# A K and V projection in one pass, a second activation buffer for the expert stage, and no zero fill of its accumulators

## The chip, the cores and the metric

The program runs on all 8 cores of one Trainium2 chip. Every core computes one batch row on its own, with no traffic between cores. The metric is device time in microseconds (us) of the slowest core.

## The reference

For each batch row (4096 tokens, 1024 features), in order: attention with rotary scaling on Q and K and a decay mask after the softmax, a residual with layer norm, a top-2 mixture of 8 experts evaluated densely (every expert is computed for every token and weighted by its gate, zero for six of eight), and again a residual with layer norm.

```python
Q = _xpos(X @ W_Q)
K = _xpos(X @ W_K, downscale=True)
V = X @ W_V
p_attn = softmax(Q @ K.T) * D            # D = 0.9 ** |n - m|
x = _layernorm(x + p_attn @ V)
logits = x @ router_w + router_b
topk_scores, topk_idx = top_k(logits, 2)
combine = softmax(topk_scores) @ one_hot(topk_idx)
for w1, b1, w2, b2, c in experts:        # 8 of them, 1024 -> 4096 -> 1024
    h = relu(x @ w1 + b1)
    acc = acc + (h @ w2 + b2) * c[..., None]
x = _layernorm(x + acc)
```

## The kernel before

The program is written as one list of instructions for each engine; a small scheduler (`Sched.emit`) derives the semaphore waits from the names that an instruction reads and writes. Each engine works through its list in the order written, and so do the two queues that issue DMAs: SP (`sync`) and POOL (`gpsimd`). Weights and activations are loaded by POOL where they are cast from f32 to bf16, by SP elsewhere. All matmuls are bf16 with 512 columns unless said otherwise, and `mm` (L277) emits every one.

**Stage 0** makes K (transposed, rotated, in `kt_s`) and V (in `v_s`), which stay in SBUF.
- K loop: 8 slabs `tb` of 512 tokens, in each 4 pairs `pr` of feature blocks, so 32 steps `idx`. A step has 16 matmuls into the two halves of `psA`, two ScalarE copies of these halves to `kf_s` (L317), and six VectorE operations on `kf_s` and a cos/sin tile `cs_s` (L324, L326, L329, L331, L333, L336; scratch areas t1 to t4 in `kf_s`). `cs_s` has two slots, each filled by two SP loads of 256 KB (`ck`, then `sk`); both write the same name, so the second is issued only when the first has landed, and the first only when the step two before has read its slot. The slab `xsl` has two slots too; the next load into a slot starts when the matmuls that read it are done.
- V loop: the V weights are loaded over the K weights in `w0_s` when the K matmuls are done, the 8 slabs are loaded a second time, and 32 token blocks `tc` have 16 matmuls each, in turn into `psA2` and `psB`, and one VectorE cast to `v_s` (L358).
- A barrier `PH_BAR0` on TensorE, VectorE and ScalarE, then the load of the Q weights over the same memory.

**Phase A** is attention for 32 query tiles. It writes the normed activations to DRAM twice: `x2k` (by token, semaphore `x2kw`) and `x2t` (transposed, `x2tw`). A barrier `PH_BARA` follows.

**Phase B** is the router and the experts, in 4 blocks `s_` of 1024 tokens. A block goes:
1. SP loads `x2ts_s` (2 MB, the block's `x2t`, one buffer) and `x2ks_s` (2 MB, read only by the layer norm at the block's end).
2. Router: for each of 8 token tiles 8 matmuls of 8 columns into `psC`, then on VectorE the addition of the bias (`lg_s`, L664, which frees `psC`) and eleven small operations with one ScalarE exponential, which end in the gates `c_s` (L701).
3. VectorE fills the 8 accumulators `acc_s` with zeros (L704).
4. 32 groups `(e_, g)`. At `g == 0`, SP has loaded one 4 KB row of `b2` to `b2r_s`; two f32 matmuls spread it over the partitions through `psC`, each copied to `b2b_s` by VectorE (L735). Then 128 matmuls `w1g` x `x2ts_s` into `psA`/`psA2` with a ScalarE relu (L752), and 128 matmuls `h` x `w2g` into `psB`, added to `acc_s` with the gate as a factor (L773; at `g == 0` first L767, which adds gate times `b2b_s`). POOL loads the weights of the next group, 2 MB for each of `w1g` and `w2g`.
5. Layer norm of the 8 tiles (`ln_chain`, L780 and L545 to L565), on VectorE and ScalarE in turn, each tile ending in an SP store of `outst_s`.

SP's list is strictly in this order: the store of a block's last tile stands ahead of the next block's `x2ts_s`, `x2ks_s` and first `b2r_s`.

Of the kernel before, what the change touches and what calls it, by code (L numbers as in the profile page):

```python
# [152 lines left out]
def build(taps=()):  # L153
# [120 lines left out]
    def mm(out, lhsT, rhs, start, stop, reads=(), writes=(), waits=(), inc=False):  # L274
# [20 lines left out]
    for tb in range(8):  # L295
        xslab_dma(tb % 2, tb)
        for pr in range(4):
            idx = tb * 4 + pr
            csl = idx % 2
            dma("sync", f"cs{csl}", cs_s[csl][:, 0:512],  # L300
                ck_d[pr * 128:(pr + 1) * 128, tb * 512:(tb + 1) * 512],
                writes=[f"cs{csl}"])
            dma("sync", f"cs{csl}", cs_s[csl][:, 512:1024],
                sk_d[pr * 128:(pr + 1) * 128, tb * 512:(tb + 1) * 512],
                writes=[f"cs{csl}"])
            for half, do in ((0, pr), (1, pr + 4)):
# [12 lines left out]
            ke, ko = kf_s[:, 0:512], kf_s[:, 512:1024]
            t1, t2 = kf_s[:, 1024:1536], kf_s[:, 1536:2048]  # L320
            t3, t4 = kf_s[:, 2048:2560], kf_s[:, 2560:3072]
# [11 lines left out]
            S.emit("vector", lambda e, o=t4, a=ke, b=St: e.tensor_mul(o, a, b),  # L333
                   reads=["kf.e0", f"cs{csl}"], writes=["kf.t4"])
            S.emit("vector", lambda e, o=kt_s[pr + 4][:, colr], a=t3, b=t4:
                   e.tensor_add(o, a, b),  # L336
                   reads=["kf.t3", "kf.t4"], writes=[f"kt{pr + 4}"])
    M["k_done_V"] = S.mark("V")

    dma("gpsimd", "gw", w0_s[:].rearrange("p (c n) -> p c n", n=D),  # L340
        wv_d.rearrange("(c p) n -> p c n", p=128), writes=["w0"])
    for tb in range(8):
        xslab_dma(tb % 2, tb)
        for tc4 in range(4):
            tc = tb * 4 + tc4
            pk = "psA2" if tc % 2 == 0 else "psB"
            ps = psA2 if tc % 2 == 0 else psB
            for di in range(DC):
                lhsT = xsl_s[tb % 2][:, di * 512 + tc4 * 128: di * 512 + tc4 * 128 + 128]
                for nb in range(2):  # L350
                    mm(ps[:, nb * 512:(nb + 1) * 512], lhsT,
                       w0_s[:, di * D + nb * 512: di * D + (nb + 1) * 512],
                       start=(di == 0), stop=(di == DC - 1),
                       reads=["w0", f"xsl{tb % 2}"],
                       writes=[f"{pk}.0", f"{pk}.1"] if nb == 0 and di == 0 else
                              [f"{pk}.{nb}"],
                       inc=(di == DC - 1 and nb == 1))
            S.emit("vector", lambda e, o=v_s[tc][:], i=ps[:]: e.tensor_copy(o, i),  # L358
                   reads=[f"{pk}.0", f"{pk}.1"], writes=[f"v{tc}"])
    M["ph0_T"] = S.mark("T")  # L360
    M["ph0_V"] = S.mark("V")
    M["ph0_S"] = S.mark("S")
    PH_BAR0 = [("T", M["ph0_T"]), ("V", M["ph0_V"]), ("S", M["ph0_S"])]

# [233 lines left out]
    for t in range(NQ + 1):  # L598
# [25 lines left out]
        if 2 <= t + 1 < NQ:  # L624
# [18 lines left out]
    NGI = len(gseq)  # L643

    for s_ in range(NS):
        dma("sync", "x2ts", x2ts_s[:].rearrange("p (c n) -> p c n", n=SUP),
            x2t_d.rearrange("(c p) n -> p c n", p=128)[:, :, s_ * SUP:(s_ + 1) * SUP],
            reads=["d.x2t"] if False else (),
            writes=["x2ts"],
            waits=PH_BARA + [("x2tw", S.mark("x2tw"))])  # L650
        dma("sync", "x2ks", x2ks_s[:].rearrange("p (c n) -> p c n", n=D),
# [4 lines left out]
        for tcl in range(NT):  # L656
            for di in range(DC):
                mm(psC[:, 0:NE],
                   x2ts_s[:, di * SUP + tcl * 128: di * SUP + tcl * 128 + 128],
                   rwb_s[:, di * NE:(di + 1) * NE],  # L660
                   start=(di == 0), stop=(di == DC - 1),
                   reads=["x2ts", "rwb"], writes=["psC"], inc=(di == DC - 1))
            S.emit("vector", lambda e, o=lg_s[:], a=psC[:, 0:NE], b=rbb_s[:]:
# [34 lines left out]
            S.emit("vector",  # L698
                   lambda e, o=c_s[:, tcl * NE:(tcl + 1) * NE], i=oh2_s[:], s=g2,
                          b=oh1_s[:]:  # L700
                   e.scalar_tensor_tensor(o, i, s, b, op0=ALU.mult, op1=ALU.add),  # L701
                   reads=["oh2", "s1.6", "oh1"], writes=[f"c.{tcl}"])
        for tcl in range(NT):
            S.emit("vector", lambda e, o=acc_s[tcl][:]: e.memset(o, 0.0),  # L704
                   writes=[f"acc{tcl}"],
                   waits=PH_BARA if s_ == 0 else ())

        for ei, (e_, g) in enumerate(gseq):
# [29 lines left out]
            for fc in range(8):  # L738
                ps, pk = hp[fc % 2]
                for di in range(DC):  # L740
                    lhsT = w1g_s[slot][:, di * 1024 + fc * 128: di * 1024 + fc * 128 + 128]
                    for nb in range(2):
                        mm(ps[:, nb * 512:(nb + 1) * 512], lhsT,
                           x2ts_s[:, di * SUP + nb * 512: di * SUP + (nb + 1) * 512],
                           start=(di == 0), stop=(di == DC - 1),
                           reads=[f"w1g{slot}", "x2ts"],
                           writes=[f"{pk}.0", f"{pk}.1"] if (di == 0 and nb == 0) else
# [7 lines left out]
            for tcl in range(8):  # L755
                for nb in range(2):
                    for fc in range(8):
# [5 lines left out]
                           inc=(fc == 7))  # L763
                ccol = c_s[:, tcl * NE + e_: tcl * NE + e_ + 1]
                if g == 0:
                    S.emit("vector", lambda e, o=acc_s[tcl][:], i=b2b_s[:], s=ccol:
                           e.scalar_tensor_tensor(o, i, s, o, op0=ALU.mult, op1=ALU.add),  # L767
                           reads=["b2b", f"c.{tcl}", f"acc{tcl}"], writes=[f"acc{tcl}"])
                for nb in range(2):
# [3 lines left out]
                           e.scalar_tensor_tensor(o, i, s, o, op0=ALU.mult, op1=ALU.add),  # L773
                           reads=[f"psB.{nb}", f"c.{tcl}", f"acc{tcl}"],
                           writes=[f"acc{tcl}"])
# [71 lines left out]
```

How the kernel before makes its waits and increments, by code:

```python
                def _(e):  # L801
                    for ws, fn, incs in steps:
                        for s, v in ws:
                            e.wait_ge(sems[s], v)
                        inst = fn(e)
                        for s, v in incs:
                            inst.then_inc(sems[s], v)
```

## Time and profile before

| | us |
|---|---|
| Two runs of the kernel | 8884.29 and 9996.79 |
| Their median | 9440.54 |
| The profiled execution | 8884.29 |
| Its span on the slowest core (core 5) | 8882.7 |
| Span of the other cores | 8862.5 to 8877.3 |
| TensorE busy | 8216.1 (92%) |
| VectorE busy | 2780.8 (31%) |
| ScalarE busy | 1546.2 (17%) |
| Work of the DMA engines | mean 76 GB/s |

The span runs from the first to the last instruction of the slowest core. A line `L277` is a line of the kernel. In a timeline row the first number is the start, the second the duration, and the brackets hold the idle time of the engine before it and what ended it.

### The profile page before, as it was taken

Reading aid. Unit: us, or ns where it says so; the run is one execution under the profiler, and the core shown is the slowest. Engines: PE = TensorE matmul, PEld = TensorE weight load, DVE = VectorE, ACT = ScalarE, POOL = GpSimd, SP = SyncE. Lnnn points to the kernel's source line nnn. Section 1 sums busy time; section 2 is a strip of 40 time slices with the busy share of each in tenths; the row PEclk is TensorE's granted clock in tenths of the full one; section 3 lists DMA queues with packets and bytes.
Section 4 is the critical chain, followed back from the end, with each engine's and each line's share of the span. In section 5 each row is a group of like instructions: output and inputs, shape, how many; then the busy total and the mean of one; then the engine's idle time right before and its main releaser. Section 6 shows DMA issues by size and latency. Waiting matters only on the chain.

```text
span 8882.7 us, 99335 instructions; the slowest of 8 cores (8862.5 to 8882.7 us)
## 1 busy us (share of the span) xinstructions
PE 8216.1 (92%) x39164; PEld 3741.8 (42%) x39164; DVE 2780.8 (31%) x4818; ACT 1546.2 (17%) x2197; POOL 269.6 (3%) x312
## 2 busy tenths in 40 slices
PE   5788859999999969999999699999999699999997
PEld 2344434444444424444444344444444244444443
DVE  5366652222222242222222322222222322222223
ACT  1033321111111111111111111111111111111111
POOL 0000000000000000000000000000000000000000
PEclk8899989999999979999999899999999799999998
DMA  6433344344444434443444434444444344444442
GB/s 123 77 73 68 73 94 74 71 74 76 76 76 74 73 82 76 76 74 71 74 76 76 95 65 71 74 76 76 76 74 72 82 76 76 73 73 74 76 76 48
DMA packets 419847, 676.15 MB, mean 76 GB/s; under 512 B 76065, under 2 KB 125346, under 8 KB 419394
## 3 DMA queue, kind: packets, MB, share of 16 engines
q0 software_dynamic: 320320, 568.36, 36.7%
q1 hardware_dynamic: 99074, 101.44, 3.7%
q8 instruction: 322, 5.28, 0.2%
q14 instruction: 131, 1.07, 0.0%
HBM read 1204.56 MB, written 33.55 MB: 139 GB/s over the span
## 4 chain that ended last, share of the span: by engine, by line
PE 88%; DVE 5%; DMA 2%; issue 2%; ACT 1%; DVEq 0%; ACTq 0%; POOL 0%; SPq 0%; POOLq 0%
PE psA L277 46%; PE psB L277 41%; PE psC L277 1%; DMA xsl<-xt 1%; DMA x2ts_s<-x2t_s 1%; DMA cs<-sk 0%; ACT exp_s L471 0%; ACT outst L565 0%; DVE v_s L780 0%; DMA cs<-ck 0%; DVE acc L704 0%; DVE qt_s L434 0%; DVE bst_s L545 0%; DVE rsc_s L428 0%; DVE bst_s L548 0%
## 5 line engine op out<-in xcount | busy, mean ns | idle before, releaser
L277 PE MATMUL psA<-x2ts_s,w1g 128*128 128x512 bf16 x16384 | 3621.4, 384 | 0.0
L277 PE MATMUL psB<-w2g,h 128*128 128x512 bf16 x16384 | 3558.8, 379 | 0.1
L773 DVE SCALAR_TENSOR_TENSOR acc<-psB,c_s,acc 128x512 f32<-128x512 f32 x2048 | 1537.4, 751 | 5294.6 <-PE psB L277 5269.8
L277 PEld LDWEIGHTS psA<-x2ts_s,w1g 128*128 128x128 bf16 x16384 | 1616.3, 99 | 2009.0 <-issue 120.6
L277 PEld LDWEIGHTS psB<-w2g,h 128*128 128x128 bf16 x16384 | 1599.1, 98 | 1938.9 <-issue 46.9
L752 ACT ACTIVATE h<-psA,b_s 128x1024 bf16<-128x1024 f32 x1024 | 1140.9, 1114 | 6040.9 <-PE psA L277 6040.9
L277 PE MATMUL psA<-kt,qt_s 128*128 128x512 bf16 x2048 | 465.2, 383 | 39.0 <-DVE qt_s L434 25.6
L767 DVE SCALAR_TENSOR_TENSOR acc<-b2b_s,c_s,acc 128x1024 f32<-128x1024 f32 x256 | 326.8, 1277 | 3.4
L277 PEld LDWEIGHTS psA<-kt,qt_s 128*128 128x128 bf16 x2048 | 197.7, 98 | 291.2 <-issue 75.6
L277 PE MATMUL psC<-rwb_s,x2ts_s 128*128 128x8 bf16 x256 | 11.3, 168 | 264.4 <-DMA x2ts_s<-x2t_s 193.5
L271 POOL DMA_DIRECT2D w1g<-w x128 | 111.9, 875 | 3958.4 <-PE psA L277 3866.1
L462 DVE TENSOR_REDUCE mq_s<-psA 128x1 f32<-128x1024 f32 x128 | 156.7, 1225 | 208.5 <-PE psA L277 208.1
L277 PE MATMUL psA<-xsl,w_s 128*128 128x512 bf16 x512 | 130.4, 416 | 97.6 <-ACT kf_s L317 58.2
L271 POOL DMA_DIRECT2D w2g<-w x128 | 111.9, 874 | 3380.4 <-PE psB L277 3353.0
L471 ACT ACTIVATE exp_s<-psA,mq_s 128x1024 bf16<-128x1024 f32 x128 | 142.1, 1110 | 179.2 <-DVE mq_s L462 107.0
L277 PE MATMUL psC<-b2r,ones_s 1*128 1x512 f32 x128 | 87.0, 764 | 78.9 <-DVE b2b_s L735 67.0
L277 PE MATMUL psB<-xq,wqb_s 128*128 128x128 bf16 x2048 | 122.2, 221 | 23.2 <-DMA xq<-xt 23.2
L277 PE MATMUL psB<-v,pt 128*128 128x512 bf16 x424 | 125.0, 459 | 19.8 <-ACT pt L528 16.8
L277 PEld LDWEIGHTS psB<-xq,wqb_s 128*128 128x128 bf16 x2048 | 119.6, 99 | 31.0 <-issue 23.7
L277 PEld LDWEIGHTS psA<-xsl,w_s 128*128 128x128 bf16 x512 | 52.0, 105 | 175.5 <-issue 130.1
L277 PEld LDWEIGHTS psC<-rwb_s,x2ts_s 128*128 128x128 bf16 x256 | 9.5, 104 | 267.7 <-issue 267.7
L556 ACT ACTIVATE s_s<-s_s 128x1 f32<-128x1 f32 x64 | 13.0, 203 | 484.6 <-DVE s_s L554 484.6
(76 smaller groups left out, 1475.7 us busy)
## 6 DMA issues: line engine op xcount, KB each, us to landing
w1g<-w POOLq DMA_DIRECT2D x128, 2048.0 KB, 13.2
w2g<-w POOLq DMA_DIRECT2D x128, 2048.0 KB, 13.1
xsl<-xt POOLq DMA_DIRECT2D x16, 1024.0 KB, 10.3
xr<-xtok SPq DMA_DIRECT2D x32, 512.0 KB, 4.1
out<-outst SPq DMA_DIRECT2D x32, 512.0 KB, 2.7
cs<-ck SPq DMA_DIRECT2D x32, 256.0 KB, 3.3
cs<-sk SPq DMA_DIRECT2D x32, 256.0 KB, 2.9
cqs<-cq SPq DMA_DIRECT2D x32, 256.0 KB, 3.8
```

Of the source, the lines that this page charges most:

```text
L271: return S.emit(eng, lambda e, o=out, i=in_: e.dma_start(out=o, in_=i), reads=reads, writes=writes, waits=waits, dma_sem=sem)
L277: e.matmul(o, l, r, start=st, stop=sp),
L462: e.reduce_max(o, i, axis=AX, negate=True),
L471: e.activation(o, i, AF.Exp, bias=b, accum_out=z),
L556: S.emit("scalar", lambda e, o=lnv, i=vep: e.activation(o, i, AF.Ln), reads=["s1.13"], writes=["s1.10"])
L752: e.activation(o, i, AF.Relu, bias=b),
L767: e.scalar_tensor_tensor(o, i, s, o, op0=ALU.mult, op1=ALU.add),
L773: e.scalar_tensor_tensor(o, i, s, o, op0=ALU.mult, op1=ALU.add),
```

## The change

Three things.

1. Stage 0: `w0_s` is twice as large and holds the K and the V weights side by side, both loaded at the start. The V loop is gone; in each step `idx` of the K loop the 16 V matmuls of token block `tc = idx` (and their cast on VectorE) stand behind the K matmuls and their copies and ahead of the six rotation operations. The slabs are loaded once. The scratch areas t3 and t4 are gone, t1 and t2 are used twice.
2. Phase B: `x2ts_s` has two buffers. The load for block `s_ + 1` is issued at the head of block `s_`, ahead of that block's `x2ks_s`. `c_s` has two buffers. `PH_BARA` now also waits for the stores of `x2k` and `x2t`.
3. The zero fill (L704) is gone; the first operation on an accumulator, at `e_ == 0, g == 0`, writes gate times `b2b_s` instead of adding it.

```diff
-    w0_s = Z.sb("w0_s", [128, DC * D], BF16)
+    w0_s = Z.sb("w0_s", [128, 2 * DC * D], BF16)
-    kf_s = Z.sb("kf_s", [128, 3072], F32)
+    kf_s = Z.sb("kf_s", [128, 2048], F32)
-    x2ts_s = Z.sb("x2ts_s", [128, DC * SUP], BF16)
+    x2ts_s = [Z.sb(f"x2ts{i}", [128, DC * SUP], BF16) for i in range(2)]
-    c_s = Z.sb("c_s", [128, NT * NE], F32)
+    c_s = [Z.sb(f"c_s{i}", [128, NT * NE], F32) for i in range(2)]
...
+    dma("gpsimd", "gwv", w0_s[:, DC * D:2 * DC * D].rearrange("p (c n) -> p c n", n=D),
+        wv_d.rearrange("(c p) n -> p c n", p=128), writes=["w0v"])
...
+            tc = idx
+            tc4 = pr
+            pk = "psA2" if tc % 2 == 0 else "psB"
+            ps = psA2 if tc % 2 == 0 else psB
+            for di in range(DC):
+                lhsT = xsl_s[tb % 2][:, di * 512 + tc4 * 128: di * 512 + tc4 * 128 + 128]
+                for nb in range(2):
+                    mm(ps[:, nb * 512:(nb + 1) * 512], lhsT,
+                       w0_s[:, DC * D + di * D + nb * 512:
+                            DC * D + di * D + (nb + 1) * 512],
...
+            S.emit("vector", lambda e, o=v_s[tc][:], i=ps[:]: e.tensor_copy(o, i),
+                   reads=[f"{pk}.0", f"{pk}.1"], writes=[f"v{tc}"])
...
-            S.emit("vector", lambda e, o=t3, a=ko, b=Ct: e.tensor_mul(o, a, b),
-                   reads=["kf.e1", f"cs{csl}"], writes=["kf.t3"])
...
+            S.emit("vector", lambda e, o=t1, a=ko, b=Ct: e.tensor_mul(o, a, b),
+                   reads=["kf.e1", f"cs{csl}"], writes=["kf.t1"])
...
-    dma("gpsimd", "gw", w0_s[:].rearrange("p (c n) -> p c n", n=D),
-        wv_d.rearrange("(c p) n -> p c n", p=128), writes=["w0"])
-    for tb in range(8):
-        xslab_dma(tb % 2, tb)
-        for tc4 in range(4):
...
     PH_BARA = [("T", M["phA_T"]), ("V", M["phA_V"]), ("S", M["phA_S"]),
-               ("tapw", S.mark("tapw"))]
+               ("tapw", S.mark("tapw")), ("x2kw", S.mark("x2kw")),
+               ("x2tw", S.mark("x2tw"))]
...
+    def x2ts_load(s_):
+        sl = s_ % 2
+        dma("sync", f"x2tsl{sl}", x2ts_s[sl][:].rearrange("p (c n) -> p c n", n=SUP),
+            x2t_d.rearrange("(c p) n -> p c n", p=128)[:, :, s_ * SUP:(s_ + 1) * SUP],
+            writes=[f"x2ts{sl}"],
+            waits=PH_BARA + [("x2tw", S.mark("x2tw"))])
+
+    x2ts_load(0)
     for s_ in range(NS):
...
+        if s_ + 1 < NS:
+            x2ts_load(s_ + 1)
         dma("sync", "x2ks", x2ks_s[:].rearrange("p (c n) -> p c n", n=D),
...
-        for tcl in range(NT):
-            S.emit("vector", lambda e, o=acc_s[tcl][:]: e.memset(o, 0.0),
-                   writes=[f"acc{tcl}"],
-                   waits=PH_BARA if s_ == 0 else ())
...
-                if g == 0:
+                if g == 0 and e_ == 0:
+                    S.emit("vector", lambda e, o=acc_s[tcl][:], i=b2b_s[:], s=ccol:
+                           e.tensor_scalar(o, i, s, None, op0=ALU.mult),
+                           reads=["b2b", f"c{par}.{tcl}"], writes=[f"acc{tcl}"],
+                           waits=PH_BARA if s_ == 0 else ())
+                elif g == 0:
```

## Rows read from the trace of the kernel before

**Rows 1.** Busy time by stretch, core 5: stretch, length, PE, PEld, DVE, ACT, POOL, PEclk, DMA

```profile
39.40:229.00 189.60, 130.36 (x512) 51.98 (x512) 120.94 (x186) 36.33 (x65) 5.68 (x7) 0.87 0.52 116
229.00:253.70 24.70, 0.00 (x0) 0.03 (x1) 3.88 (x6) 0.00 (x0) 2.19 (x3) 0.56 1.03 154
253.70:368.50 114.80, 113.42 (x512) 50.65 (x512) 39.19 (x32) 0.00 (x0) 5.26 (x6) 0.98 0.41 61
...
1254.00:1320.90 66.90, 6.89 (x69) 3.40 (x70) 23.41 (x105) 2.26 (x12) 3.50 (x4) 0.50 1.01 192
1320.90:3130.30 1809.40, 1802.74 (x8221) 808.06 (x8220) 471.01 (x590) 285.22 (x256) 55.08 (x63) 0.99 0.41 74
3130.30:3222.60 92.30, 6.99 (x70) 3.42 (x70) 48.26 (x154) 14.78 (x32) 0.87 (x1) 0.52 0.39 114
```

**Rows 2.** Waits of TensorE, whole run: total us, times, longest us

```profile
PE psC L277 <- DMA x2ts_s<-x2t_s: 193.5, 4, 54.5
...
PE psA L277 <- DMA xsl<-xt: 65.1, 2, 39.4
...
PE psA L277 <- ACT kf_s L317: 58.2, 24, 9.4
```

**Rows 3.** Timeline of stage 0: its first matmuls

```profile
39.39 9.46 PE L277 MATMUL psA<-xsl,w_s 128*128 128x512 bf16 x32 [39.39 <-DMA xsl<-xt]
```

**Rows 4.** Timeline of stage 0: one step's rotation on VectorE

```profile
224.44 0.69 DVE L324 TENSOR_TENSOR kf_s<-kf_s,cs 128x512 f32<-128x512 f32 x1
...
225.84 0.69 DVE L329 TENSOR_TENSOR kt<-kf_s 128x512 bf16<-128x512 f32 x1
226.45 0.68 DVE L331 TENSOR_TENSOR kf_s<-kf_s,cs 128x512 f32<-128x512 f32 x1
227.05 0.69 DVE L333 TENSOR_TENSOR kf_s<-kf_s,cs 128x512 f32<-128x512 f32 x1
...
227.84 0.69 DVE L336 TENSOR_TENSOR kt<-kf_s 128x512 bf16<-128x512 f32 x1
```

**Rows 5.** Timeline of stage 0: the last two casts and the first load behind the barrier

```profile
363.77 1.23 DVE L358 CAST v<-psA 128x1024 bf16<-128x1024 f32 x1 [2.23 <-PE psA L277]
367.23 1.23 DVE L358 CAST v<-psB 128x1024 bf16<-128x1024 f32 x1 [2.23 <-PE psB L277]
368.53 0.38 SPq L271 DMA_DIRECT2D cqs<-cq  x1
```

**Rows 6.** DMA issues: queue, count, size, us to landing; cs beside an xsl load

```profile
w_s<-wv POOLq DMA_DIRECT2D x1, 2048.0 KB, 18.4
...
cs<-ck SPq DMA_DIRECT2D x1, 256.0 KB, 8.6
...
cs<-sk SPq DMA_DIRECT2D x1, 256.0 KB, 5.0
...
w_s<-wk POOLq DMA_DIRECT2D x1, 2048.0 KB, 25.6
```

**Rows 7.** Timeline between the first and the second block of phase B

```profile
3174.16 0.16 DVE L561 SCALAR_TENSOR_TENSOR s_s<-mv_s,s_s 128x1 f32<-128x1 f32 x1 [0.69 <-ACT s_s L558]
...
3185.27 0.17 DVE L664 TENSOR_TENSOR lg_s<-psC,rbb_s 128x8 f32<-128x8 f32 x1 [10.95 <-PE psC L277]
...
3211.46 0.91 DVE L704 MEMSET acc<- 128x1024 f32 x1 [0.16 <-issue]
...
3219.80 0.63 DVE L735 COPY b2b_s<-psC 128x512 f32<-128x512 f32 x1
```

**Rows 8.** Timeline ahead of the first block: the x2ks load, the first b2 matmul

```profile
1257.85 1.01 SPq L271 DMA_DIRECT2D x2ks_s<-x2k_s  x1
...
1306.90 2.04 PE L277 MATMUL psC<-b2r,ones_s 1*128 1x512 f32 x2 [3.07 <-DVE s_s L670]
```

**Rows 9.** DMA issues at that place: us from issue to landing

```profile
x2ks_s<-x2k_s SPq DMA_DIRECT2D x1, 2048.0 KB, 46.3
```

**Rows 10.** Tile x2ts_s, its four loads (the longest is block 1's)

```profile
DMA to landing us min/median/max: 8.4/8.4/25.7
```

More of the change, by code:

```diff
@@ L318, in build @@
                        reads=[f"psA.{half}"], writes=[f"kf.e{half}"])
+            tc = idx
[8 more added lines that the diff above has]
+                            DC * D + di * D + (nb + 1) * 512],
+                       start=(di == 0), stop=(di == DC - 1),
+                       reads=["w0v", f"xsl{tb % 2}"],
+                       writes=[f"{pk}.0", f"{pk}.1"] if nb == 0 and di == 0 else
+                              [f"{pk}.{nb}"],
+                       inc=(di == DC - 1 and nb == 1))
+            S.emit("vector", lambda e, o=v_s[tc][:], i=ps[:]: e.tensor_copy(o, i),
+                   reads=[f"{pk}.0", f"{pk}.1"], writes=[f"v{tc}"])
             ke, ko = kf_s[:, 0:512], kf_s[:, 512:1024]
             t1, t2 = kf_s[:, 1024:1536], kf_s[:, 1536:2048]
-            t3, t4 = kf_s[:, 2048:2560], kf_s[:, 2560:3072]
             Ct, St = cs_s[csl][:, 0:512], cs_s[csl][:, 512:1024]
@@ L330, in build @@
                    reads=["kf.t1", "kf.t2"], writes=[f"kt{pr}"])
-            S.emit("vector", lambda e, o=t3, a=ko, b=Ct: e.tensor_mul(o, a, b),
-                   reads=["kf.e1", f"cs{csl}"], writes=["kf.t3"])
-            S.emit("vector", lambda e, o=t4, a=ke, b=St: e.tensor_mul(o, a, b),
-                   reads=["kf.e0", f"cs{csl}"], writes=["kf.t4"])
-            S.emit("vector", lambda e, o=kt_s[pr + 4][:, colr], a=t3, b=t4:
-                   e.tensor_add(o, a, b),
-                   reads=["kf.t3", "kf.t4"], writes=[f"kt{pr + 4}"])
-    M["k_done_V"] = S.mark("V")
-    dma("gpsimd", "gw", w0_s[:].rearrange("p (c n) -> p c n", n=D),
-        wv_d.rearrange("(c p) n -> p c n", p=128), writes=["w0"])
-    for tb in range(8):
-        xslab_dma(tb % 2, tb)
-        for tc4 in range(4):
[L345 to L359, printed above, removed]
+            S.emit("vector", lambda e, o=t1, a=ko, b=Ct: e.tensor_mul(o, a, b),
+                   reads=["kf.e1", f"cs{csl}"], writes=["kf.t1"])
+            S.emit("vector", lambda e, o=t2, a=ke, b=St: e.tensor_mul(o, a, b),
+                   reads=["kf.e0", f"cs{csl}"], writes=["kf.t2"])
+            S.emit("vector", lambda e, o=kt_s[pr + 4][:, colr], a=t1, b=t2:
+                   e.tensor_add(o, a, b),
+                   reads=["kf.t1", "kf.t2"], writes=[f"kt{pr + 4}"])
     M["ph0_T"] = S.mark("T")
@@ L362, in build @@
     M["ph0_S"] = S.mark("S")
+    M["k_done_V"] = S.mark("V")
     PH_BAR0 = [("T", M["ph0_T"]), ("V", M["ph0_V"]), ("S", M["ph0_S"])]
@@ L643, in build @@
     NGI = len(gseq)
-    for s_ in range(NS):
[L646 to L650, printed above, removed]
+    def x2ts_load(s_):
[5 more added lines that the diff above has]
+    x2ts_load(0)
+    for s_ in range(NS):
+        par = s_ % 2
+        xk = f"x2ts{par}"
+        x2t = x2ts_s[par]
+        cc = c_s[par]
+        if s_ + 1 < NS:
+            x2ts_load(s_ + 1)
         dma("sync", "x2ks", x2ks_s[:].rearrange("p (c n) -> p c n", n=D),
@@ L658, in build @@
                 mm(psC[:, 0:NE],
-                   x2ts_s[:, di * SUP + tcl * 128: di * SUP + tcl * 128 + 128],
+                   x2t[:, di * SUP + tcl * 128: di * SUP + tcl * 128 + 128],
                    rwb_s[:, di * NE:(di + 1) * NE],
                    start=(di == 0), stop=(di == DC - 1),
-                   reads=["x2ts", "rwb"], writes=["psC"], inc=(di == DC - 1))
+                   reads=[xk, "rwb"], writes=["psC"], inc=(di == DC - 1))
             S.emit("vector", lambda e, o=lg_s[:], a=psC[:, 0:NE], b=rbb_s[:]:
@@ L743, in build @@
                         mm(ps[:, nb * 512:(nb + 1) * 512], lhsT,
-                           x2ts_s[:, di * SUP + nb * 512: di * SUP + (nb + 1) * 512],
+                           x2t[:, di * SUP + nb * 512: di * SUP + (nb + 1) * 512],
                            start=(di == 0), stop=(di == DC - 1),
-                           reads=[f"w1g{slot}", "x2ts"],
+                           reads=[f"w1g{slot}", xk],
                            writes=[f"{pk}.0", f"{pk}.1"] if (di == 0 and nb == 0) else
@@ L763, in build @@
                            inc=(fc == 7))
-                ccol = c_s[:, tcl * NE + e_: tcl * NE + e_ + 1]
-                if g == 0:
+                ccol = cc[:, tcl * NE + e_: tcl * NE + e_ + 1]
+                if g == 0 and e_ == 0:
[4 more added lines that the diff above has]
+                elif g == 0:
                     S.emit("vector", lambda e, o=acc_s[tcl][:], i=b2b_s[:], s=ccol:
                            e.scalar_tensor_tensor(o, i, s, o, op0=ALU.mult, op1=ALU.add),
-                           reads=["b2b", f"c.{tcl}", f"acc{tcl}"], writes=[f"acc{tcl}"])
+                           reads=["b2b", f"c{par}.{tcl}", f"acc{tcl}"],
+                           writes=[f"acc{tcl}"])
                 for nb in range(2):
@@ L773, in build @@
                            e.scalar_tensor_tensor(o, i, s, o, op0=ALU.mult, op1=ALU.add),
-                           reads=[f"psB.{nb}", f"c.{tcl}", f"acc{tcl}"],
+                           reads=[f"psB.{nb}", f"c{par}.{tcl}", f"acc{tcl}"],
                            writes=[f"acc{tcl}"])
```

5 lines of the change are left out of this document (3 added, 2 removed).

## The prediction

> **What bounds the kernel now.** I read the busy time by stretch first, then TensorE's waits, then the timeline around each place that the diff touches. The stretches show a kernel bound by TensorE [rows 1]: a block of phase B takes 1809.4 us with TensorE busy for 1802.7 at a granted clock of 0.99, and there are four. Nothing in the change shortens that. What can be saved is where TensorE stands still. In the K stretch it is busy for 130.4 of 189.6 us, then idle for 24.7, while the V stretch is nearly full. Between two blocks it does 7 us of work in 92.3. The waits name the causes [rows 2]: 58.2 us for the copies to `kf_s`, 65.1 for slabs (the start and the V loop's start), 193.5 for `x2ts_s` at the heads of the four blocks. The question is how much of each goes, because a wait is named after the release that came last, and another may stand just behind it.
>
> **Stage 0.** In the kernel before it runs from the first matmul at 39.39 to the first load behind the barrier at 368.53, 329.1 us [rows 3, 5].
>
> TensorE's work in the new loop: a group of 16 matmuls takes 3.46 us (two casts, one per group, start that far apart [rows 5]), so a step with 32 takes 6.91, and 32 steps 221.1. The first 32 matmuls took 9.46 us cold [rows 3], 2.6 more than 6.91; the start stays cold, so this is added.
>
> Does TensorE wait inside a step? Count from the end of V(i). The cast comes 0.3 us later and takes 1.2. Then come the six rotation operations of step i, which now stand behind it on VectorE. Before, from L324 to L333, the last that reads `kf_s` and `cs_s`, are 2.6 us plus 0.7 [rows 4]. The shared t1 adds a dependency where L331 followed L329 by 0.61; a dependent pair stands about 0.8 apart, so 0.2 more. `kf_s` is free at 1.5 + 3.3 + 0.2 = 5.0, the first copy of K(i+1) frees its half of `psA` at 5.7, and K(i+2) wants it at 6.91. So the loop runs at TensorE's pace with about 1.2 us to spare, and the 58.2 us of waits go: VectorE's work per step (1.2 + 4.1 + 0.2 = 5.5 us) is below 6.91. This is also the cover that hides the rotation and the casts.
>
> The spare is thin, so the cos/sin loads matter. A slot is released at about 5.0 and must be full for the rotation of step i+2, at 2 x 6.91 + 1.5 = 15.3, and TensorE stalls from 16.5. That leaves 11.5 us for a pair. Beside a slab load a `ck` took 8.6 and a `sk` 5.0 [rows 6], 13.6 in sequence: 2.1 late. Slab loads occur beside the loop in 6 of the 8 slabs (two are loaded ahead), so the stall is between 0 and 6 x 2.1 = 13. A slab load now starts only once in 27.6 us, so most pairs are clear of it; I take 5.
>
> The end: before, the barrier came one cast behind the last matmul. Now rotation follows the cast: 0.3 + 1.2 + 4.1 + 0.2 = 5.8 us. Sum: 221.1 + 2.6 + 5 + 5.8 = 234.5 against 329.1, a gain of 94.6.
>
> The start: the V weights are now in POOL's queue ahead of the first slab, and the first matmul waits for that slab. The same load took 18.4 us at its old place, the K weights 25.6 at the start [rows 6]; the first had nothing ahead, so I take 18.4, with 8.4 (a load of the same 2 MB in SBUF with nothing beside it [rows 10]) and 25.6 as bounds. The Trainium skill, "DMA: Bandwidth & Descriptors" (Where 436 GB/s comes from), gives about 358 GB/s from HBM for one core; by an estimate from it, the 4.19 MB of f32 weights would take 11.7 us and the sum would be 6.7 us lower. Row and page differ (4.19 MB in 18.4 us is 228 GB/s), and the row decides. Stage 0 net: 94.6 - 18.4 = **76.2 us gained**.
>
> **Heads of blocks 2 to 4.** TensorE waits 54.5 us at each for `x2ts_s`. Most of that is not the load. The last matmul is at 3130, and VectorE is in the layer norm of the old block until 3174.3 (L561); SP's load stands behind the last store; the router's first addition L664 is at 3185.27 [rows 7]. With the second buffer the router's first tile is computed at once. But its addition stands behind the whole layer norm in VectorE's list, and the next router tile waits for `psC`, which that addition frees. So the wait becomes one for L664, which runs at 3174.4: the gain is 3185.3 - 3174.4 = 10.9 us. The router keeps its pace (VectorE sets it). Then the eight zero fills go, on the path because TensorE waits for the `b2b_s` copy behind them: 3219.8 - 3211.46 = 8.3 us [rows 7]. Together 19.2, three times: **57.6 us gained**. The first `b2` row still has two 2 MB loads ahead of it on SP, as before; at 8.4 us each [rows 10], from the issue behind the last store at 3176, it lands by 3193, while its matmul now wants it at about 3197. That is hidden, by 4 us.
>
> **Head of block 1.** Here the four first weight loads (8 MB) run beside SP's, the DMA engines are at 1.01 of their time, and the granted clock is 0.50 [rows 1]. The first load on SP took 25.7 us [rows 10], so it landed at about 1283.1; the second landed at 1257.85 + 46.3 = 1304.2, 21.1 us later [rows 8, 9]. The first `b2` row is behind it, and its matmul ran at 1306.90: just in time. The change puts a third 2 MB load (block 2's) ahead of `x2ks_s`, and so ahead of that row. It lands near 1304.2 + 21.1 = 1325.3. From the row to the first expert matmul are 2.0 (the f32 pair [rows 8]), 0.1 and 2.8 (copy and second pair, 3219.80 to 3222.6 [rows 1, 7]), together 4.9: start at 1330.2 against 1320.9, **9.3 us lost**, although the zero fills go here too. Bounds: the load costs 8.4 (when the weights are through) to 25.7 [rows 10]: 3.4 gained to 13.9 lost; if the row doesn't queue behind, 8.3 gained. POOL's weights now also wait about 2 us for the last store; they have 50 us of cover or more.
>
> At no cost: the first accumulation (one operation for one, while TensorE runs 27 us of `w1g` matmuls), the second `c_s`, the prefetch inside a block (2 MB in 1809 us with DMA at 0.41).
>
> **The sum.** 76.2 + 57.6 - 9.3 = 124.5 us off 8884.3: **8760 us**, 1.4% less. The median of 9440.54 is the middle of 8884.29 and 9996.79 and describes neither; the forecast is against the first.
>
> **Rivals.**
> - *The whole head wait goes.* If the router didn't stand behind the layer norm, a head would cost only the router: L664 near 3131 and the rest unchanged but for the zero fills, 54 + 8.3 = 62 us saved three times, 8632 us. The order of VectorE's list speaks against it: L664 is emitted behind all of `ln_chain`.
> - *The b2 row isn't held up in block 1.* Then 17.6 us less: 8742. That it came within 3 us of `x2ks_s` before speaks against; no row shows its landing itself. The skill's page "DMA: Bandwidth & Descriptors" (Queues, rings and completion order) has each engine take its ring in order, but adds that a load on one engine says nothing of the other 15, so the row might be ahead by part of a load. The landings of [rows 9, 10] agree with the order and don't show the rest.
> - *The cos/sin loads set the pace of stage 0.* If every pair took 13.6, two steps would take 13.6 + 3.5 (rotation to release), a step 8.55: 32 x 1.64 = 52 more in place of the 5, 8807. It decides from a pair of 10.3 us. Half as many slab loads speak against.
> - *Slower than before: the expert blocks lose pace.* `w1g`, `w2g`, `h` and `x2ts_s` all move in SBUF, and the granted clock might settle lower. 124.5 / 4 = 31 us per block, 1.7% of 1809.4, eats the gain; at 3% the time is 8760 + 217 = 8977, and slower by over 2% (9062) needs 4.2%. Blocks 1 and 2 before are alike, with `psA` and `psB` reading different buffers, and the clock is 0.99 [rows 1], so nothing points there.
>
> **How the numbers follow.** Chances: the forecast 0.60, `b2` not held up 0.20, cos/sin bound 0.08, whole wait gone 0.04, blocks slower 0.08 (half of it by over 2%). The bounds: all low (no stall -5, start -10, block 1 -17.6) give 8727; all high (+8, +7.2, +4.6) give 8780. With the cos/sin rival half way, and the 0.3% by which the cores' own spans differ, the range is 8722 to 8802; it leaves out some 2 in 10. A 2% change, about what a measurement of this kernel can tell from none, is 178 us, more than the sum: faster by over 2% only by the first rival, 0.04; slower by over 2% 0.04; within 2% 0.92.
>
> **What would show it.** Stage 0: first matmul near 58, barrier near 292, no second idle stretch, TensorE waiting for `kf_s` under 13 us in all. Heads 2 to 4: waits named after L664 instead of `x2ts_s`, and 73 us between blocks instead of 92.3. Head 1: the first `b2` matmul near 1325 - 76 = 1249. I am wrong if the first slab lands much after 65, if the rotation holds up `psA`, or if a block is longer than 1815.

## The result and the profile after

The changed kernel takes 0.9844 times the time of the kernel before, 95% interval 0.9811 to 0.9877: about 1.6% less. The profiled execution took 8739.63 us (span 8737.9 on core 1, the other cores 8718.0 to 8735.9) against 8884.29 before; 8760 was forecast. In many executions of either kernel one die or both had a lower granted clock (0.80 to 0.95 instead of 0.96 to 0.97), so the medians over all executions, 9145.4 after (outside the forecast range of 8722 to 8802, which has no term for such a clock) and 9942.76 before, mix two things, and all that follows reads executions, or single stretches and cores, at the full clock.

Core 5, the slowest before, by stretch: length, PE, PEld, DVE, ACT, POOL, PEclk, DMA share, GB/s. It is the view of [rows 1].

```profile
51.30:278.80 227.50, 224.19 (x1024) 100.31 (x1024) 158.80 (x218) 35.74 (x65) 5.24 (x6) 1.00 0.43 99
...
1173.00:1238.50 65.50, 6.83 (x68) 3.37 (x68) 16.18 (x97) 2.48 (x14) 3.50 (x4) 0.50 0.97 201
1238.50:3047.00 1808.50, 1801.89 (x8229) 808.55 (x8228) 466.77 (x590) 285.24 (x256) 55.08 (x63) 0.99 0.42 75
3047.00:3119.50 72.50, 6.91 (x65) 3.20 (x63) 41.03 (x147) 14.78 (x32) 0.88 (x1) 0.52 0.49 145
```

The K stretch, the hole behind it and the V stretch, 329.1 us from [rows 3] to [rows 5], have become one stretch in which TensorE works 224.2 of 227.5 us, at a granted clock of 1.00 (0.87 in the K stretch before). An expert block is what it was, 1808.5 us against 1809.4. The head of a later block went from 92.3 to 72.5 us.

TensorE's waits on the same core, the view of [rows 2]: total, times, longest.

```profile
PE psC L277 <- DVE lg_s L671: 209.6, 31, 44.0
...
PE psC L277 <- DVE b2b_s L738: 32.1, 32, 1.6
...
PE psC L277 <- DMA b2r<-b: 20.6, 1, 20.6
PE psC L277 <- DMA x2ts<-x2t_s: 20.2, 1, 20.2
...
PE psA L277 <- ACT kf_s L319: 2.7, 5, 0.9
```

`kf_s` fell from 58.2 to 2.7 us. `x2ts` is waited for once, not four times. In its place stand 44.0 us for the router's first addition (L671, which was L664) at each later head, and a wait that no row of before has: 20.6 us for a 4 KB row of `b2`.

The head of block 2, timeline of TensorE (start, duration, and in brackets the idle time before and its releaser):

```profile
3046.75 0.34 PE L277 MATMUL psC<-rwb_s,x2ts 128*128 128x8 bf16 x8
3091.11 0.35 PE L277 MATMUL psC<-rwb_s,x2ts 128*128 128x8 bf16 x8 [44.01 <-DVE lg_s L671]
...
3113.61 2.04 PE L277 MATMUL psC<-b2r,ones_s 1*128 1x512 f32 x2 [2.93 <-DVE lg_s L671]
3117.20 2.04 PE L277 MATMUL psC<-b2r,ones_s 1*128 1x512 f32 x2 [1.55 <-DVE b2b_s L738]
3119.18 3.17 PE L277 MATMUL psA<-x2ts,w1g 128*128 128x512 bf16 x7
```

and VectorE at the same place, the counterpart of the first rows of [rows 7]:

```profile
3090.69 0.16 DVE L558 SCALAR_TENSOR_TENSOR s_s<-mv_s,s_s 128x1 f32<-128x1 f32 x1 [0.69 <-ACT s_s L555]
3090.79 0.17 DVE L671 TENSOR_TENSOR lg_s<-psC,rbb_s 128x8 f32<-128x8 f32 x1
```

The first router tile runs at once, and then TensorE stands until VectorE has ended the last tile of the layer norm: the addition comes 0.1 us behind it, where it came 11.1 us behind it in [rows 7].

Head of block 1, the SP queue and then TensorE (before: [rows 8]):

```profile
1176.81 1.00 SPq L271 DMA_DIRECT2D x2ts<-x2t_s  x2
1177.84 8.66 SPq L271 DMA_DIRECT2D x2ks_s<-x2k_s  x1
1186.54 52.40 SPq L271 DMA_DIRECT2D b2r<-b  x3
```

```profile
1212.66 0.36 PE L277 MATMUL psC<-rwb_s,x2ts 128*128 128x8 bf16 x8 [2.82 <-DVE lg_s L671]
1233.57 2.04 PE L277 MATMUL psC<-b2r,ones_s 1*128 1x512 f32 x2 [20.56 <-DMA b2r<-b]
1236.55 2.04 PE L277 MATMUL psC<-b2r,ones_s 1*128 1x512 f32 x2 [0.94 <-DVE b2b_s L738]
1238.53 1.89 PE L277 MATMUL psA<-x2ts,w1g 128*128 128x512 bf16 x4
```

Since core 5 reached the last landmark 13 us behind the cores' mean before and only 5 behind it now, the change is best measured on four landmarks, each a mean over the cores (us from the span's start):

| landmark | before | after | difference | forecast |
|---|---|---|---|---|
| first K matmul | 37.6 | 50.7 | +13.1 | +18.4 |
| first Q matmul | 380.7 | 304.3 | -76.4 | -76.2 |
| first `w1g` matmul | 1310.0 | 1231.3 | -78.7 | -66.9 |
| last `w1g` matmul | 8793.5 | 8652.5 | -141.0 | -124.5 |

So stage 0 gave 76.4, the head of block 1 another 2.3 (9.3 lost was forecast), and the three later heads 62.3, or 20.8 each (19.2 was forecast).

### The profile page after: what moved, and what is told of

It reads as the page before. It is cut to its first block, busy times and chain, and to the rows that moved or that the text cites. A ratio compares the mean times of both kernels' runs of the same rounds, so it can differ in the third digit from the quotient of the medians.

```text
span 8737.9 us, 99338 instructions; the slowest of 8 cores (8718.0 to 8737.9 us)
## 1 busy us (share of the span) xinstructions
PE 8192.7 (94%) x39164; PEld 3738.4 (43%) x39164; DVE 2733.0 (31%) x4786; ACT 1546.9 (18%) x2197; POOL 262.6 (3%) x304
## 4 chain that ended last, share of the span: by engine, by line
PE 89%; DVE 5%; issue 2%; DMA 2%; ACT 1%; DVEq 0%; SPq 0%; POOL 0%; ACTq 0%; POOLq 0%
PE psA L277 47%; PE psB L277 41%; PE psC L277 1%; DMA b2r<-b 1%; DMA xsl<-xt 1%; ACT exp_s L468 0%; DVE v_s L789 0%; ACT outst L562 0%; DMA cs<-sk 0%; DVE qt_s L431 0%; DVE bst_s L542 0%; DVE rsc_s L425 0%; DVE bst_s L545 0%; DVE b2b_s L738 0%; DMA xq<-xt 0%
## 5 line engine op out<-in xcount | busy, mean ns | idle before, releaser
L277 PE MATMUL psA<-x2ts,w1g 128*128 128x512 bf16 x16384 | 3621.9, 384 | 0.0
L277 PEld LDWEIGHTS psA<-x2ts,w1g 128*128 128x128 bf16 x16384 | 1615.6, 99 | 2007.4 <-issue 118.7
L775 DVE SCALAR_TENSOR_TENSOR acc<-b2b_s,c_s,acc 128x1024 f32<-128x1024 f32 x224 | 285.9, 1276 | 2.9
## 6 DMA issues: line engine op xcount, KB each, us to landing
w2g<-w POOLq DMA_DIRECT2D x128, 2048.0 KB, 13.1
xsl<-xt POOLq DMA_DIRECT2D x8, 1024.0 KB, 11.7
```

What stands on the lines that cost most here:

```text
L277: e.matmul(o, l, r, start=st, stop=sp),
```

## The experiments

Below, "Q", "expert" and "last" are the last three landmarks. Where a die is named, the means over its four cores are compared with the same cores of before: die 0 (cores 0 to 3) 378.1, 1307.8, 8791.6; die 1 383.3, 1312.2, 8795.5.

### Each part alone

**p1_merge**, the kernel before with the merged K and V loop only:

```diff
-    w0_s = Z.sb("w0_s", [128, DC * D], BF16)
+    w0_s = Z.sb("w0_s", [128, 2 * DC * D], BF16)
...
+            tc = idx
...
+            S.emit("vector", lambda e, o=v_s[tc][:], i=ps[:]: e.tensor_copy(o, i),
```

> The kernel before with the merged stage 0 alone. If the gains of the parts simply add: first matmul near 50 us (the V weights in front of the first slab cost about 12), the first Q matmul about 83 us earlier than in the kernel before, block heads unchanged (92 us each), span near 8801. If the gain of stage 0 is partly given back further on (attention or block 1 waiting longer for memory), the first expert matmul is less than 75 us earlier and the span above 8815.

Die 1: Q 308.0, expert 1237.9, last 8721.1, which is -75.3, -74.3 and -74.4; spans 8791.9 to 8804.8. What stage 0 gains passes undiminished through attention and all four blocks. TensorE waits for `kf_s` at most 7.2 us in all on a core of this die.

**p2_buffers**, the kernel before with the two buffers of `x2ts_s` and `c_s`, the new order on SP and the longer barrier; the zero fills stay:

```diff
-    x2ts_s = Z.sb("x2ts_s", [128, DC * SUP], BF16)
+    x2ts_s = [Z.sb(f"x2ts{i}", [128, DC * SUP], BF16) for i in range(2)]
...
-               ("tapw", S.mark("tapw"))]
+               ("tapw", S.mark("tapw")), ("x2kw", S.mark("x2kw")),
+               ("x2tw", S.mark("x2tw"))]
...
+        if s_ + 1 < NS:
+            x2ts_load(s_ + 1)
```

> The kernel before with the two buffers of x2ts_s and c_s, the longer barrier and the new order of SP's loads; stage 0 and the zero fills as before. My theory (vector list holds the router): TensorE waits about 44 us at the heads 2 to 4 for the router's first addition, each head is 81 us instead of 92, so 33 less; in block 1 the first b2 row lands near 57 us behind the barrier and the zero fills lie in its shadow, so about 1 less. Span near 8850. If the load were the whole wait, a head would be about 38 us and the span near 8720.

Die 0: 379.6, 1307.3, 8756.2. Q to expert is 2.0 us shorter, the three heads give 34.9 (11.6 each; 10.9 was forecast for this part). TensorE's waits (core 0):

```profile
PE psC L277 <- DVE lg_s L674: 209.7, 31, 44.0
...
PE psC L277 <- DVE b2b_s L746: 58.1, 32, 10.3
...
PE psC L277 <- DMA b2r<-b: 19.5, 1, 19.5
```

The new wait for the `b2` row belongs to this part, and so does the new name of the head wait.

**p3_nofill**, the kernel before without the zero fill:

```diff
-        for tcl in range(NT):
-            S.emit("vector", lambda e, o=acc_s[tcl][:]: e.memset(o, 0.0),
...
+                if g == 0 and e_ == 0:
+                    S.emit("vector", lambda e, o=acc_s[tcl][:], i=b2b_s[:], s=ccol:
+                           e.tensor_scalar(o, i, s, None, op0=ALU.mult),
```

> The kernel before without the zero fills alone. My theory: each of the four heads loses the eight fills, 8.3 us each, 33 in all, span near 8850; the wait for the b2b_s copy falls from 67 to about 34 us. If the fills were hidden behind another wait (the b2 row in block 1), that head gains nothing: near 8858.

Die 1: 379.2, 1301.2, 8760.1. Of the 35.4 us by the last landmark, 4.1 were there before Q, where nothing differs from before, so they are no gain of this part; 6.9 lie at block 1 and 24.4 at the later heads, 8.1 each (8.3 was forecast). The wait for `b2b_s` fell to 32.5 us, longest 1.6.

The later heads add up to within 3 us: 34.9 + 24.4 = 59.3 against 62.3 measured for the whole change. Block 1 does not: 2.0 + 6.9 against 2.3. There the fills ran while TensorE waited for the row, so once part 2 is in, taking them away gives nothing.

### The b2 row of block 1

**q1_row_first**, the changed kernel with the loads for the next `x2ts` and for `x2ks_s` moved behind the first `b2` row on SP:

```diff
-        if s_ + 1 < NS:
-            x2ts_load(s_ + 1)
-        dma("sync", "x2ks", x2ks_s[:].rearrange("p (c n) -> p c n", n=D),
...
+                if ei == 0:
+                    if s_ + 1 < NS:
+                        x2ts_load(s_ + 1)
+                    dma("sync", "x2ks", x2ks_s[:].rearrange("p (c n) -> p c n", n=D),
```

> The changed kernel with SP's loads of the next x2ts_s and of x2ks_s moved behind the first b2 row of each block. My theory (the row stands in the ring behind two loads in block 1): the 20.5 us wait for the b2 row goes, the first expert matmul follows the router at once, about 17 us earlier, span near 8722. If the row is late because the memory is busy with the weights, whatever stands in front of it, nothing moves: 8739.

Of this run the head of block 1 alone is read (core 5):

```profile
1204.38 0.35 PE L277 MATMUL psC<-rwb_s,x2ts 128*128 128x8 bf16 x8 [2.82 <-DVE lg_s L664]
1207.77 2.04 PE L277 MATMUL psC<-b2r,ones_s 1*128 1x512 f32 x2 [3.04 <-DVE s_s L670]
1211.63 2.04 PE L277 MATMUL psC<-b2r,ones_s 1*128 1x512 f32 x2 [1.82 <-DVE b2b_s L738]
1213.61 2.74 PE L277 MATMUL psA<-x2ts,w1g 128*128 128x512 bf16 x6
```

The row's matmul now stands 3.4 us behind the last router tile instead of 20.9. Core 5 by itself overstates the gain (Q to expert 908.0 us instead of 931.3): over cores 2 to 5 the stretch takes 911.3 us in the mean, against 926.9 on the same cores of the changed kernel, 15.5 less, and d3 below, which has the row ahead of the large loads as well, gives 15.3 over all cores. The waits say the same: 19.6 us for the row in the mean over the cores became 3.0, and 0.9 came back at the second half of the row. The row was held by the large loads ahead of it in its queue: that is shown. The Trainium skill, "DMA: Bandwidth & Descriptors" (Queues, rings and completion order), has each engine take its ring in order; the trace agrees: 20.6 us of waiting on core 5 with the three loads ahead, none for the row without the last two of them.

**q4_hold_weights**, q1 and the first expert weights held until the first `x2ts` has landed:

```diff
-                wg_dma(e_, g, 0, waits=PH_BARA)
+                wg_dma(e_, g, 0, waits=PH_BARA + [("x2tsl0", S.mark("x2tsl0"))])
```

> The changed kernel with the b2 row ahead of SP's large loads (as in the run with the row first) and the first four weight loads held until the first x2ts_s has landed. In the changed kernel the weights start 0.5 us behind x2ts_s, which lands in 16 us; in the kernel before they start ahead of it and it takes 25.7. If what x2ts_s pays is contention with the weights, it lands in 9 to 10 us now, the router and the first expert matmul follow 6 us earlier than with the row first alone, and the first weights are there in time (10 + 13 us against 36): about 23 us in all, span near 8716. If the first expert matmul then waits for w1g, the hold costs more than it gives.

Die 0: 303.3, 1209.7, 8630.5, against 303.2, 1230.4 and 8653.1 for that die of the changed kernel: 20.8 us at block 1, 22.6 at the end. q1 alone gave 15.5 there, so the hold adds some 5 us, where 6 were expected. They lie in the load of `x2ts`. The first router matmul on core 5, where the wait was 20.2 us:

```profile
1191.53 0.35 PE L277 MATMUL psC<-rwb_s,x2ts 128*128 128x8 bf16 x8 [15.27 <-DMA x2ts<-x2t_s]
```

Over the cores this wait was 16.5 to 21.0 us and is now 12.4 to 15.3. TensorE waited for none of the held weights.

### The start

**q3_wv_behind_slab**, the changed kernel with the V weights loaded behind the first slab:

```diff
-    dma("gpsimd", "gwv", w0_s[:, DC * D:2 * DC * D].rearrange("p (c n) -> p c n", n=D),
-        wv_d.rearrange("(c p) n -> p c n", p=128), writes=["w0v"])
...
+        if tb == 0:
+            dma("gpsimd", "gwv",
```

> The changed kernel with the load of the V weights moved behind the first slab in POOL's queue. If POOL's loads land one after the other: first matmul back at 34 to 39 us, V(0) waits for its weights until about 50, where the first K matmul is now, so V(0) starts 6 us earlier than in the changed kernel, span near 8733. If loads share the engines instead, the first matmul comes at 45 or later and nothing is gained.

A miss: 8743.44 us, Q at 305.5 (304.3 without). TensorE's start on core 5:

```profile
39.84 5.19 PE L277 MATMUL psA<-xsl,w_s 128*128 128x512 bf16 x16 [39.84 <-DMA xsl<-xt]
51.47 6.18 PE L277 MATMUL psA<-w_s,xsl 128*128 128x512 bf16 x16 [6.45 <-DMA w_s<-wv]
57.49 3.62 PE L277 MATMUL psA<-xsl,w_s 128*128 128x512 bf16 x16
```

K starts 11.5 us earlier, but V of the first token block waits for the same bytes. The second group is slow once more, 6.18 us at a granted clock of 0.57, where in the changed kernel it takes 3.62 at 1.00 and only the first was slow:

```profile
51.34 5.83 PE L277 MATMUL psA<-xsl,w_s 128*128 128x512 bf16 x16 [51.34 <-DMA xsl<-xt]
57.00 3.62 PE L277 MATMUL psA<-w_s,xsl 128*128 128x512 bf16 x16
```

The next K group starts at 57.49, and in the changed kernel at 60.46: of the 11.5 us 3.0 are left, and at Q, where the cores of this run spread from 298.7 to 311.9, none. Both orders are bound by K weights, V weights and slab together: the last of the three is there at 51.5 us here and at 51.3 in the changed kernel.

### What stands behind the head wait

The prediction's first rival was that the whole head wait goes. It did not, by VectorE's order. The next kernels take the obstacles away one after the other.

**d1_router_ahead**, the router of block `s_ + 1` emitted ahead of the layer norm of block `s_`:

```diff
+        if s_ + 1 < NS:
+            for tcl in range(NT):
+                router_tile(s_ + 1, tcl)
+
         for tcl in range(NT):
             S.emit("vector",
```

> The changed kernel with the router of block s+1 emitted between the last expert group of block s and its layer norm. My theory: a head lasts as long as the chain on VectorE (26 us router, 44 us layer norm, 3 us b2b_s copies), in whatever order: the router's wait for its first addition shrinks from 44 to about 1 us, the wait for the first b2b_s copy grows to about 45, the head stays at 73 us, span 8739. If the router's place behind the layer norm were the cause by itself, the head would shrink to under 50 us and the span to 8670.

A miss. Of this run only the head, in which TensorE is idle, is read (core 1): it took 90.7 us, not 73. TensorE waited 64.9 us for the `b2` row, and SP's queue says why:

```profile
3306.07 39.29 SPq L271 DMA_DIRECT2D out<-outst  x8
3345.52 0.38 SPq L271 DMA_DIRECT2D x2ts<-x2t_s  x1
3346.05 0.86 SPq L271 DMA_DIRECT2D x2ks_s<-x2k_s  x1
3347.01 18.15 SPq L271 DMA_DIRECT2D b2r<-b  x3
```

The row stands behind the eight stores, which follow the layer norm. With the router moved the layer norm also ends later, so the row does too.

**d2_router_inside**, each router tile inside a `w1g` step of the last group but one:

```diff
+                if ei == NGI - 2 and s_ + 1 < NS:
+                    router_tile(s_ + 1, fc)
```

> The changed kernel with each router tile of block s+1 emitted behind one of the eight relu steps of the last group but one of block s, where VectorE is idle. My theory: the 26 us of the router leave the head, which falls from 73 to about 47 us (layer norm and the copies of the b2 row); three heads give 76, span near 8663. If the small operations hold up the relu on ScalarE or the matmuls around them, the block grows by up to 25 us and the gain is lost: above 8700.

Half a miss: the head is 64.6 us (core 1), not 47, and 59.6 of them are the wait for the row:

```profile
3345.37 2.04 PE L277 MATMUL psC<-b2r,ones_s 1*128 1x512 f32 x2 [59.60 <-DMA b2r<-b]
```

**d5_row_ahead**, d2 and the row issued ahead of the stores:

```diff
+        if s_ + 1 < NS:
+            dma("sync", "b2r0", b2r_s[0][0:1, :], b2_d[0:1, :], writes=["b2r0"])
         for tcl in range(NT):
```

> As the run with the router inside the last group but one, but the first b2 row of the next block is issued ahead of the layer norm's stores on SP. There the head was 65 us, not the 47 that I expected, because TensorE waited 60 us for that row, which stood behind the eight stores and two 2 MB loads. My theory now: with the row ahead, the head is what VectorE needs, 44 us of layer norm and 3 us of copies: 47 to 48 us; TensorE's wait is then put down to a b2b_s copy, 45 us, three times; span near 8664. If VectorE's list is not the bound under it, the head is shorter than 44.

8671.55 us. The last landmark is at 8585.8, 66.7 before that of the changed kernel, or 22 a head. Now VectorE's list is the obstacle again, by another instruction (core 1):

```profile
3034.62 1.12 PE L277 MATMUL psC<-b2r,ones_s 1*128 1x512 f32 x2
3078.98 2.04 PE L277 MATMUL psC<-b2r,ones_s 1*128 1x512 f32 x2 [43.24 <-DVE b2b_s L747]
```

The copy of the spread row stands behind the layer norm. From the first of these matmuls to the first `w1g` matmul are 46.3 us.

**d3_both_inside**, d2 with the layer norm tiles of block `s_` inside the first group of block `s_ + 1` (two buffers `v2_s`), and SP's large loads behind them:

```diff
+                if ei == 0 and s_ > 0:
+                    ln_tile(s_ - 1, fc)
...
+            if ei == 0:
+                block_loads(s_)
```

> As before, and the layer norm of block s is emitted tile by tile between the eight w1 steps of the first group of block s+1 (two v2_s buffers, SP's large loads behind them). My theory: nothing is left in the head but the two b2 row matmuls and copies, about 5 us instead of 72.5; the layer norm needs 4 to 5 us a tile on VectorE against 3.5 us a step, so the first adds to the accumulators are late and TensorE loses 5 to 15 us there. Three heads give about 180 us, block 1 another 17 for the row, the end 5 to 10: span near 8535, ratio to the kernel before 0.961. If ScalarE (layer norm and relu in one list) becomes the bound, the first group grows by over 30 us and the span stays above 8600.

8524.83 us. A head is gone (core 6):

```profile
3029.70 4.26 PE L277 MATMUL psB<-w2g,h 128*128 128x512 bf16 x19
3033.89 1.12 PE L277 MATMUL psC<-b2r,ones_s 1*128 1x512 f32 x2
3035.96 1.09 PE L277 MATMUL psC<-b2r,ones_s 1*128 1x512 f32 x2 [0.94 <-DVE b2b_s L759]
3036.99 3.50 PE L277 MATMUL psA<-x2ts,w1g 128*128 128x512 bf16 x9
```

From the last `w2g` matmul to the first `w1g` matmul are 3.1 us instead of 72.5. Expert to last is 7233.2 us (means over the cores) against 7421.2: 62.7 less for each of three heads. The rest of the 69 us fits the router's 7 us on TensorE, which now lie inside a block.

### A version that beats both

**e1_b2_by_dma**, d3 with the hold of q4, and every `b2` row spread over the partitions by its load instead of by TensorE:

```diff
-                for nb in range(2):
-                    mm(psC[:], ones_s[0:1, :],
-                       b2r_s[e_ % 2][0:1, nb * 512:(nb + 1) * 512],
...
+                dma("sync", f"b2b{e_ % 2}", b2b_s[e_ % 2][:],
+                    b2_d[e_:e_ + 1, :].broadcast_to([128, D]), writes=[f"b2b{e_ % 2}"],
+                    waits=PH_BARA if se < 2 else ())
```

> As the run with both inside, with the first weights held until the first x2ts_s has landed, and with each b2 row spread over the partitions by its load (512 KB on SP, two buffers) instead of by two f32 matmuls and two copies through psC. The 64 f32 matmul pairs and the waits for the copies took 2 x 1.4 + 1.0 us or more at each of 32 places, so 110 to 115 us go, and 6 from the hold: span near 8415, ratio to the kernel before 0.947. If the matmuls were hidden behind the relu of the group before, less than 40 us go.

> The same kernel as in the run with the b2 rows spread by their loads, for a profile on which its stretches can be read beside the others and for a ratio with an interval. Expected from its fastest time, 8366.5 us: span near 8365; no TensorE wait named after the b2b_s copy; a block of 32 groups near 1780 us against 1808 (8 rows at 3.5 us each); ratio to the kernel before 0.942.

**e1_again** is the same kernel. It took 8366.49 us in the first run and 8364.28 in the second, where the kernel before took 8891.31 and 8893.42: 8364.28 / 8892.4 = 0.941, from too few executions for an interval. The first time is 49 us below what was expected. The cause can be read on core 6 of e1_again: from the first `w1g` matmul of block 1 (1215.6) to that of block 2 (2989.5) are 1773.9 us; in d3 on the same core, 1222.6 to 3037.0, 1814.4. That is 40.5 us for eight rows, 5.1 each; 31 of them come behind the first `w1g` matmul (157 us), and with the 7.0 by which that matmul is earlier this makes 164, against the 8524.83 - 8366.49 = 158 by which the kernels differ. In the timeline of d3 a spreading inside block 1 shows as 3.1 to 4.0 us, the first of them as 3.9:

```profile
1444.73 1.12 PE L277 MATMUL psC<-b2r,ones_s 1*128 1x512 f32 x2
1446.79 1.90 PE L277 MATMUL psC<-b2r,ones_s 1*128 1x512 f32 x2 [0.94 <-DVE b2b_s L759]
1448.62 13.71 PE L277 MATMUL psA<-x2ts,w1g 128*128 128x512 bf16 x50
```

The rest is in the granted clock. Core 6 of d3, behind this spreading and then up to the next (the columns are those of the first view above; the last but two is the granted clock), and core 6 of e1_again at the same place:

```profile
1446.90:1453.80 6.90, 6.90 (x15) 2.05 (x16) 1.98 (x2) 0.00 (x0) 0.00 (x0) 0.51 1.02 177
1454.00:1675.00 221.00, 218.95 (x995) 99.27 (x1014) 57.08 (x72) 35.62 (x32) 7.00 (x8) 1.00 0.40 71
```

```profile
1446.00:1454.00 8.00, 8.00 (x39) 3.63 (x38) 0.00 (x0) 2.94 (x3) 0.00 (x0) 1.00 1.09 206
```

Behind each of the seven spreadings inside block 1 of d3 the granted clock is at 0.50 (1.2 GHz instead of 2.4) for 3.4 or 6.8 us, 34 us in all; in e1_again it stays at 1.00 there. Half of 34 is 17, and eight spreadings of 3.1 us at the full clock are 25: 42 us, against the 40.5 measured.

The hold costs something here that it did not cost in q4. Nothing stands between the router and the first expert matmul any more, and that matmul waited 6.3 to 7.9 us for its weights on all eight cores, more than the 5 us that the hold gave. This kernel was not run without it.

## Where the prediction was right, and which step failed

The step that failed is in the head of block 1: a load that was put down at 25.7 us, as in the kernel before, took 15.5, and a loss of 9.3 us became a gain of 2.3. The term of the start was too large as well (18.4, measured 13.1). The waits and their order came as forecast.

**Stage 0: right.** From the first matmul to the first load behind the barrier 234.5 us were forecast; on core 5 it is 51.34 to 283.79, 232.5. The steps are 6.91 us, the cold start is there, and the stalls for `kf_s` are 2.7 us where 5 were taken out of 0 to 13, so the cos/sin rival (8807) falls. The end is as counted: the last cast, then six rotation operations:

```profile
278.29 1.22 DVE L336 CAST v<-psB 128x1024 bf16<-128x1024 f32 x1 [1.49 <-PE psB L277]
...
283.01 0.69 DVE L354 TENSOR_TENSOR kt<-kf_s 128x512 bf16<-128x512 f32 x1
```

**The start: a term mis-sized.** 18.4 us were put down for the V weights, taken from their load at the old place [rows 6]; the first matmul moved by 13.1. The issues after:

```profile
w_s<-wk POOLq DMA_DIRECT2D x1, 2048.0 KB, 28.3
w_s<-wv POOLq DMA_DIRECT2D x1, 2048.0 KB, 39.4
```

Issued 0.9 us apart (2.6 and 3.5), they landed 12.0 apart. Behind another load in its queue, this one cost less than the time from issue to landing that it had with no weights ahead of it. The estimate that the prediction worked out from the Trainium skill's 358 GB/s ("DMA: Bandwidth & Descriptors", Where 436 GB/s comes from), 11.7 us, was the nearer one. The other side is that the sum was made on core 5, whose stage 0 was slow before: from first K to first Q matmul the cores' mean went from 343.1 to 253.6, 89.5 less, where 94.6 was forecast. The two errors, 5.3 and 5.1, have nothing to do with each other; that they cancel in the 76.4 is luck.

**Heads of blocks 2 to 4: right.** The wait took the name of the router's addition and the head is 72.5 us where 73 was forecast. Both terms are confirmed alone: 11.6 (p2) and 8.1 (p3) against 10.9 and 8.3. That the `b2` row is hidden there held, but by little: its matmul follows its issue by 12.7 us in d1 and d2, where it is waited for, so here, issued at 3094.29, it was there by about 3107 (an estimate), 7 us ahead of its matmul; 4 were forecast.

**Head of block 1: right mechanism, wrong sign.** The row waits behind three large loads, 20.6 us, as forecast, and its matmul runs at 1233.6 (1249 was forecast). The step that failed is "the first load on SP took 25.7 us", carried over as if it stayed so. It landed after 15.5 us, at 1192.3. The spacing behind it was right: `x2ks_s`, the last load ahead of the row, landed after 55.0 us, at 1232.8, two loads of 20.3 later where 21.1 were forecast. With the landing of [rows 10] it would have been 1176.8 + 25.7 + 42.2 = 1244.7 (the other 4 us to 1249 are core 5's larger gain in stage 0).

What differs is the order of the start. Before, POOL's first weights were issued at 1255.30 and SP's load at 1257.39, 2.1 us later; now the longer barrier holds the weights to 1177.26, 0.45 behind SP's 1176.81. The prediction named that wait and gave it no effect on others. From SP's issue to the router's first matmul, which waits for the load, the cores take:

| | first weights | us |
|---|---|---|
| before | 2.1 to 2.3 us ahead | 21.8 to 25.8 |
| p1 (die 1), barrier as before | 2.1 to 2.3 us ahead | 22.7 to 25.7 |
| p2 (die 0), the longer barrier | 0.45 us behind | 12.3 to 15.6 |
| the changed kernel | 0.45 us behind | 12.2 to 16.4 |
| q1 (cores 2 to 5), next loads behind the row | 0.45 us behind | 12.3 to 15.8 |
| q4, weights held | 8.5 to 11.1 us behind | 8.1 to 10.6 |

So the change of stage 0 is not the cause (p1), nor are the further loads on SP (q1); the head start is what is left in part 2. The barrier was not undone by itself, since the weights would then overwrite memory that the last store still reads, so this last step is supported, not shown.

**The rivals.** The whole head wait did not go (8632), for the reason given; d3 is what it takes. The row of block 1 was held (the rival was that it is not): q1 gives 15.5 us for it, near the 17.6. The expert blocks did not lose pace.

**The whole.** By terms, with the cores' means: start 5.3 and block 1 11.6 better than forecast, the later heads 4.7 better, the rest of stage 0 5.1 worse, together 16.5 us: the last landmark moved by 141.0 where 124.5 was forecast.

## What to carry to other kernels

Price a removed wait by the next release, and look for it in each in-order list that feeds the place: here the second buffer gave 11.6 us of a 54 us wait, since VectorE's list came next, then SP's, then VectorE's again, and only moving router, row and layer norm together emptied the head. Put a small load that is wanted soon ahead of large ones that are not (15.5 us for a 4 KB row). Cost a load at a queue's end by what it adds to the queue, and ask of a longer barrier what else it now lets pass first.

## What was not expected of the hardware

- A 2 MB load on SP landed after 25.7 us when the weights on POOL's queue had a start of 2.1 us, after 15.5 when they came 0.45 us later, and within 10.6 when they were held (core 5 in all three).
- Two equal cast loads (4.19 MB of f32 each) in one queue landed 12.0 us apart; one with no other weights ahead of it took 18.4 [rows 6].
- Spreading one row over the partitions with f32 matmuls and two copies cost 5.1 us of TensorE's time each: 3.1 in the timeline, and then 3.4 or 6.8 us at a granted clock of 0.50 instead of 1.00. Spread by the load, it cost none that shows in a block, and the clock stayed at 1.00.
- After a pause of 6.45 us (q3) a group of 16 matmuls took 6.18 us instead of 3.62, at a granted clock of 0.57 instead of 1.00.
